# Storing the value rows of all four groups in the score pass of a graph attention layer

### Which function is being tuned?

```python
K = (enh @ Wk + bk).reshape(N, H, D)            # H = 4, D = 64: 256 floats a node
V = (enh @ Wv + bv).reshape(N, H, D)
mod_k = K[src] + 0.2 * rel_w[edge_relations][:, None, :]
scores = einsum('ehd,ehd->eh', Q[dst], mod_k) / D ** 0.5
ex = exp(scores - segment_max(scores, dst)[dst])
w = ex / segment_sum(ex, dst)[dst]
agg = segment_sum(w[:, :, None] * V[src], dst)
```

### Which lines change?

The score pass gathers whole rows for group 3 too and stores their value halves as those of the others, with one more semaphore that guards the buffer. The aggregate's load of the second half takes all 8 tiles, and its index, its gathers and their semaphores are gone.

```diff
@@ stage_scores
-        v_out = [sem(f"s_v_out{g}") for g in range(GROUPS - 1)]
+        v_out = [sem(f"s_v_out{g}") for g in range(GROUPS)]
                     for g in (2 * h, 2 * h + 1):
-                        if g == GROUPS - 1:
-                            continue
                         sp.wait_ge(gathered[g], (i + 1) * (16 * GROUP))
                         sp.nop(nofuse=True)
                         sp.dma_start(R["v"][bass.ds(i * 2 + h, 1)].rearrange("a p n -> (a p) n")
...
-                                     ACT.Copy, scale=2.0 if g == GROUPS - 1 else 1.0).then_inc(S["index_ready"], 1)
+                                     ACT.Copy).then_inc(S["index_ready"], 1)
...
-                    if g < GROUPS - 1:
-                        pool.wait_ge(v_out[g], i * 16)
+                    pool.wait_ge(v_out[g], i * 16)
...
                     for b in range(GROUP):
-                        last = g == GROUPS - 1
-                        nc.gpsimd.indirect_dma_start(out=kv[:, g * GROUP + b, 0:C if last else 2 * C], out_offset=None,
-                                                     in_=R["kv"].rearrange("n (a c) -> (n a) c", a=2) if last else R["kv"],
+                        nc.gpsimd.indirect_dma_start(out=kv[:, g * GROUP + b, :], out_offset=None, in_=R["kv"],
                                                      in_offset=bass.IndirectOffsetOnAxis(ap=index[:, g, b:b + 1], axis=0)
                                                      ).then_inc(gathered[g], 16)
@@ stage_aggregate
-                    n = HALF - h * GROUP
-                    sp.dma_start(v[:, h, 0:n].rearrange("p u c -> p (u c)"),
-                                 R["v"][bass.ds(i * 2 + h, 1)].rearrange("a p n -> (a p) n")[:, 0:n * C]
-                                 ).then_inc(v_in[h], 16)
+                    sp.dma_start(v[:, h].rearrange("p u c -> p (u c)"),
+                                 R["v"][bass.ds(i * 2 + h, 1)].rearrange("a p n -> (a p) n")).then_inc(v_in[h], 16)
...
-                    if h == 1:
-
-                        act.wait_ge(tail_in, (i + 1) * (16 * GROUP))
-                        act.nop(nofuse=True)
-                        indices(i + 1)
...
-                for b in range(GROUP):
-                    nc.gpsimd.indirect_dma_start(out=v[:, 1, GROUP + b, :], out_offset=None,
-                                                 in_=R["kv"].rearrange("n (a c) -> (n a) c", a=2),
-                                                 in_offset=bass.IndirectOffsetOnAxis(ap=index[:, b:b + 1], axis=0)
-                                                 ).then_inc(tail_in, 16)
...
-                    if h == 1:
-                        pool.wait_ge(tail_in, (i + 1) * (16 * GROUP))
...
-                pool.wait_ge(S["pool_done"], i * 2 + 3)
-                gather(i + 1)
```

More of the change, by code:

```diff
@@ L647, in _ @@
                 sp.wait_ge(rows_in[h], 48 * (TURNS_E + 1))
-            for g in range(GROUPS - 1):
+            for g in range(GROUPS):
                 sp.wait_ge(v_out[g], 16 * TURNS_E)
@@ L951, in stage_aggregate @@
         ex = sb("a_ex", [P, 2, HALF, H])
-        index = sb("a_index", [P, GROUP], I32)
         odd = sb("a_odd_sums", [P, RBLK, AGG])
@@ L955, in stage_aggregate @@
         v_in = [sem(f"a_v_in{h}") for h in range(2)]
-        tail_in = sem("a_tail_in")
-        names = "zeroed started index_ready ex_ready pool_done act_done dve_done summed added whole pool_whole"
+        names = "zeroed started ex_ready pool_done act_done dve_done summed added whole pool_whole"
         CUT = 17
@@ L1019, in _ @@
             pool.wait_ge(S["started"], 1)
-            def gather(turn):
-                pool.wait_ge(S["index_ready"], turn + 1)
-                pool.nop(nofuse=True)
-                for b in range(GROUP):
-                    nc.gpsimd.indirect_dma_start(out=v[:, 1, GROUP + b, :], out_offset=None,
-                                                 in_=R["kv"].rearrange("n (a c) -> (n a) c", a=2),
-                                                 in_offset=bass.IndirectOffsetOnAxis(ap=index[:, b:b + 1], axis=0)
-                                                 ).then_inc(tail_in, 16)
-            gather(0)
             with pool.Fori(0, TURNS_E) as i:
@@ L1045, in _ @@
                     nc.gpsimd.tensor_copy(w[:, h, :, C:], ex[:, h]).then_inc(S["pool_done"], 1)
-                pool.wait_ge(S["pool_done"], i * 2 + 3)
-                gather(i + 1)
-            pool.wait_ge(tail_in, (TURNS_E + 1) * (16 * GROUP))
             pool.wait_ge(S["added"], T + 8)
```

### Where does the old version spend its time?

How to read it: one execution, slowest core, us unless ns; L and a number is a source line. 1 busy time by engine, 2 the same in 40 slices (tenths; PEclk the granted TensorE clock), 3 DMA queues, 4 the chain that set the end, 5 groups by cost and what they waited for, 6 DMA issues and landing times. The chain is left out here.

```text
span 2950.3 us, 48361 instructions
## 1 busy us (share of the span) xinstructions
PE 2333.7 (79%) x11236; PEld 1426.1 (48%) x11237; DVE 1987.2 (67%) x3229; ACT 896.1 (30%) x2909; POOL 1718.0 (58%) x1674
## 2 busy tenths in 40 slices
PE   7999957888888888888834777777746999967997
PEld 4555533333333333333323555555534565546886
DVE  6777766877787777787776779677856666441111
ACT  2333310000000000000005777677732555522221
POOL 2222227777777777777726888788866434123442
PEclk9999975555555555555556899899977999989999
DMA  3222219999999999999953555555534535355441
GB/s 98 87 82 89 89 62 281 305 294 304 298 299 305 296 297 304 297 301 300 286 113 114 186 183 195 173 177 190 177 94 150 179 133 184 113 180 193 169 171 55
DMA packets 300718, 575.36 MB, mean 195 GB/s; under 512 B 36050, under 2 KB 191446, under 8 KB 293883
## 3 DMA queue, kind: packets, MB, share of 16 engines
q1 hardware_dynamic: 219051, 311.61, 31.2%
q0 software_dynamic: 81344, 263.09, 29.6%
q10 hardware_dynamic: 272, 0.00, 0.0%
HBM read 427.61 MB, written 147.89 MB: 195 GB/s over the span
## 5 line engine op out<-in xcount | busy, mean ns | idle before, releaser
L691 POOL DMA_INDIRECT s_kv<-kv_d,s_index x832 | 793.0, 953 | 281.4 <-issue 234.7
L753 PE MATMUL s_q_ps<-q,s_is_dst 128*128 x2496 | 684.4, 413 | 199.1 <-DVE s_key L729 174.8
L1119 PE MATMUL a_sum_ps<-a_w,a_is_dst 128*128 128x260 f32 x1664 | 434.4, 419 | 180.9 <-POOL a_w L1045 106.3
L1119 PEld LDWEIGHTS a_sum_ps<-a_w,a_is_dst 128*128 128x128 f32 x1664 | 337.5, 208 | 277.7 <-DVE a_odd_sums L1084 102.7
L1012 ACT ACTIVATE a_w<-a_v,a_ex 128x64 f32<-128x64 f32 x1664 | 407.8, 333 | 97.0 <-PE a_sum_ps L1119 75.7
L753 PEld LDWEIGHTS s_q_ps<-q,s_is_dst 128*128 128x128 bf16 x2496 | 240.6, 122 | 331.1 <-issue 218.0
L725 DVE TENSOR_TENSOR s_key<-s_kv,s_rel_ps 128x1024 f32<-128x1024 f32 x208 | 252.9, 1216 | 215.2 <-DMA s_kv<-kv_d,s_index 113.1
L758 PEld LDWEIGHTS s_rel_ps<-rel,s_is_kind 64*128 64x128 bf16 x2496 | 151.2, 114 | 338.0 <-issue 338.0
L1026 POOL DMA_INDIRECT a_v<-kv_d,a_index x212 | 234.4, 1106 | 97.9 <-POOL a_w L1045 44.2
L758 PE MATMUL s_rel_ps<-rel,s_is_kind 64*128 64x64 bf16 x2496 | 282.2, 236 | 0.0
L655 ACT ACTIVATE s_index<-src 128x4 int32 (+1 forms) x208 | 42.4, 205 | 772.7 <-DMA s_kv<-kv_d,s_index 735.3
(11 more groups left out here) (296 smaller groups left out, 3036.8 us busy)
## 6 DMA issues: line engine op xcount, KB each, us to landing
v_d<-s_kv SPq DMA_DIRECT2D x156, 512.0 KB, 4.8
a_v<-v_d SPq DMA_DIRECT2D x52, 1024.0 KB, 4.8
s_local<-local_d SPq DMA_DIRECT2D x106, 256.0 KB
a_v<-v_d SPq DMA_DIRECT2D x52, 512.0 KB
xh_d<-h_hid SPq DMA_DIRECT2D x24, 1024.0 KB, 7.3
s_kind<-type_d SPq DMA_DIRECT2D x212, 64.0 KB
s_kv<-kv_d,s_index POOLq DMA_INDIRECT x832
kv_d<-pkv SPq DMA_DIRECT2D x50, 256.0 KB, 2.0
```

What stands on the lines that cost most here:

```text
L691: nc.gpsimd.indirect_dma_start(out=kv[:, g * GROUP + b, 0:C if last else 2 * C], out_offset=None, in_=R["kv"].rearrange("n (a c) -> (n a) ...
L753: nc.tensor.matmul(q_ps[b][:, u, :], is_dst[:, h, e], M["q3"][:, bass.ds(regs[g * GROUP + u], 1), j, :] .rearrange("p a c -> p (a c)"), st ...
L1119: ins = nc.tensor.matmul(sum_ps[u][:], is_dst[:, h, u, :], w[:, h, u, :], start=True, stop=True)
```

### What were the times without the change?

| | |
|---|---|
| median of three runs | 2959.09 us |
| profiled execution, its own time | 2952.04 us |
| its span | 2950.3 us |
| mean granted TensorE clock | 0.764 of full speed |
| busy: TensorE matmul, VectorE, GpSimd, ScalarE | 2333.7, 1987.2, 1718.0, 896.1 us |
| bytes moved | 575.36 MB: plain transfers 311.61, gathers 263.09 |

### What did the forecast say?

The prediction took the DMA engines to bound the score pass and VectorE the aggregate: 2959 + 135 - 45, about 3049 us, taken as 3045 us for some better overlap of DMA time; range 2930 to 3100 us.

### What happened to the run time?

The kernel now needs 2.9% less time.

The changed kernel takes 2871.4 us (median of 8 runs, 2866.01 to 2874.6) against 2956.34 us for the kernel before, measured with it: ratio 0.9708, 95% interval 0.9696 to 0.9719. It is 85 us faster.

What follows compares the result with a forecast made beforehand.

Steps and rivals of the forecast that it cites:

- The limit moves from GpSimd to the DMA engines: Score pass: added gathers and stores take 23.0 us a turn on the DMA engines, above GpSimd's 19.97 us; about +135 us.
- VectorE would bound the aggregate at about 10.6 us a turn: Aggregate: without the late gathers VectorE bounds the loop, 0.85 us less in each of 52 turns, about -45 us.
- the volume of the aggregate's transfers stays: Aggregate: its transfer volume stays as it was; no term of its own in the sum.
- The strongest way to the other side: Score pass: DMA share no hard limit, GpSimd still sets the turn, only the aggregate's gain left; 2912 us, faster 0.21.

### Why was the prediction wrong?

It forecast 3045 us, slower, by a score pass 135 us longer and an aggregate 45 us shorter. The kernel went from 2956.34 to 2871.4 us. The main cause of the measured outcome is that the aggregate was bound by GpSimd's own time, which the four gathers a turn filled: without them it fell from 592.5 to 484.3 us, and the score pass paid only 29.7 us for it. Two steps failed, the price of the score pass's added bytes and the engine that bounds the aggregate; both errors went the same way.

**"The limit moves from GpSimd to the DMA engines", +135 us: mis-sized more than fourfold.** This is the step that turned the sign. It took the busy share of the 16 DMA engines, 95.5% in the score pass, as the fill of a vessel: 6.0 MB a turn cost 19.25 us, so 7.1 MB must cost 22.5 us. (Its arithmetic slipped here too: 23.0 less 20.15 is 2.85 us and not 2.6, which would have made +148 us.) In runs that varied what is gathered and stored, the price was not constant. Whole rows for the fourth group, without their store, left the turn at 20.16 us while the rate rose from 300 to 326 GB/s. With every store made twice, 9.2 MB a turn, the engines moved 392 GB/s at a summed share of 105.8%, in a turn of 23.4 us. Only below the load of before did the price hold: without stores the share was 82.2%, near the 81% worked out. In the changed kernel GpSimd's starts still nearly set the turn, 20.69 us, with 0.5 us more than before; beyond the fixed 0.30 us each, GpSimd's waits for a store's landing grew from 0.2 to 14.6 us per 800 us, of the 21 us that the turns grew by in that time (a store landed after 6.9 instead of 4.8 us). With the changed score pass alone, before the old aggregate, the kernel took 2989.51 us, 35 us more. The Trainium skill (DMA: Bandwidth & Descriptors, "Where 436 GB/s comes from") says that for transfers between HBM and SBUF the HBM side, some 358 GB/s a core, binds; the same page calls this each core's part when both cores of an HBM domain stream, and here one core ran. With the stores doubled 392 GB/s were moved, gathers from HBM and stores to it together, so here it did not bind, and the measurement decides.

**That VectorE would bound the aggregate at about 10.6 us a turn, -45 us: wrong engine and wrong price.** VectorE's busy time was put at 10.2 us a turn of 11.4, a sum that holds two things besides work. Its comparison of 1.22 us had a mean of 1.77 us because about half of them met GpSimd's multiplication and stood still for much of its 1.9 us: 1.1 us a turn. And the records of its adds overlap, 0.41 us each at starts 0.33 us apart: counted once, VectorE was busy 79% of the time and not 89%, another 1.2 us a turn. Some 7.9 us of work are left, and after the change VectorE is busy for just that, 402.0 of 470 us or 7.9 us of each 9.2 us turn. The same profile showed GpSimd fuller: over 350 us its gathers, multiplications and copies are 135.0 + 116.1 + 41.6 = 292.7 us, and most of the 59.8 us before its gathers are fixed, 0.30 us before each and 0.85 us after its own copy, so they were occupation and not slack. In the turns of 10.7 us GpSimd ran without a free moment from one multiplication to the next. Two runs show that this was the bound. With four gathers a turn put back into the changed aggregate, into a tile that nobody reads, it took 582.7 us: 98 of the 108 us came back, though no one waited for their data. And with VectorE's comparison cut to an eighth in the old kernel the aggregate fell by 61 us only, to turns of 10.1 us, which is what GpSimd's shorter copies and gathers account for.

**That the volume of the aggregate's transfers stays: right, and without weight.** With 1 MB loads in both halves GpSimd waited 1.2 us in 300 us for them.

**The strongest way to the other side, 2912 us: right in direction and in its first half.** GpSimd's starts did go on setting the score turn. It was 41 us too slow, mainly because it took over the -45 us. With the measured -108 us and +30 us it would have come to some 2880 us. The chance of 0.21 given to faster rested on this one mechanism; that the 95.5% had never been seen to be a limit was the reason to give it more.

The old aggregate's turns of 12.7 us are GpSimd's time as well: in all thirteen, two of the four gather instructions overlapped a comparison of VectorE and took 1.57 to 2.05 us instead of 1.0 and 0.95. With the comparison cut to an eighth these turns are gone.

What stays open: why the price of a gathered byte falls when stores are added beside it; what put a gap of 5.4 us before one gather in the old aggregate's turn of 17.2 us; and what sets the new turn of 9.2 us. No engine is full in it: VectorE is busy for 402.0 and ScalarE for 409.1 of 470 us, and GpSimd, TensorE and VectorE each wait for one of the others.

### What carries over to other kernels?

A busy share of the DMA engines near 100% is no ceiling until a run with more bytes has shown by how much the time grows (here 17% more bytes cost 2.7% of the turn, and 30% more on top of that 13%); look first at what issues the transfers, and at whether its starts are back to back. Take an engine's busy time from a view that counts overlapping records once, and not from the sum of its rows. It can contain its neighbour's: where one operation has two durations, price it by the shorter, find what the longer ones coincide with, and ask what happens to both engines when the neighbour's work moves. Count as occupation the fixed gaps between an engine's own instructions (0.30 us before each gather here), since that is where a full engine looks idle.

### What was not expected of the hardware?

- The shares of the two DMA queues can sum to more than all the time of sixteen engines, 101.3% and 105.8%, so the times of their packets overlap. Gathers moved 301 GB/s of their own share at 300 GB/s in all, and 395 at 392.
- VectorE with two SBUF inputs and GpSimd exclude each other for whole instructions, in both directions: a comparison of 1.22 us took 3.08 us behind a multiplication of 1.91 us, and a copy of 0.2 us took 1.22 us behind the comparison. GpSimd's gather instructions met the same: one of 0.95 us took 1.84 us behind a comparison, all 43 of more than 1.1 us overlapped one, and their mean was 1089 ns beside the full comparison and 963 ns beside the small one.
- TensorE's granted clock in the aggregate was 0.91 of full speed (2.4 GHz) before and 1.00 after, by the stretches below, in which it was busy 73% and 82% of the time; its matmuls went from a mean of 421 to 389 ns. Before, it waited 49.5 of 350 us for GpSimd's copies and 43.8 for VectorE; after, 54.3 of 300 us for VectorE. With the comparison cut to an eighth the clock was 0.98 and the turns were still 10.1 us long with GpSimd full, so the clock alone does not bring the 9.2 us. What it gives beside the lighter GpSimd no run separates. The columns are the stretch, its length, busy us of PE, PEld, DVE, ACT and POOL, the clock, the DMA share and GB/s; the kernel before, then after:

```profile
1600.00:2170.00 570.00, 417.44 (x1601) 324.40 (x1600) 452.21 (x905) 408.94 (x1751) 470.04 (x400) 0.91 0.55 184
```

```profile
1620.00:2090.00 470.00, 384.93 (x1632) 299.41 (x1632) 402.03 (x917) 409.09 (x1723) 260.67 (x203) 1.00 0.64 226
```
